# Low parts of split weights: accumulating DMAs in place of GpSimd subtractions

**Profiler page.** One profiled execution on the slowest core, in us unless ns is written; L12 is line 12 of the kernel. 1 busy time (PEld: TensorE's weight loads), 2 busy tenths in 40 slices (PEclk: granted clock), 3 DMA queues, 4 the chain that ended last, 5 costly groups with the idle time before them and its releaser, 6 DMA issues.

```text
span 385.8 us, 5532 instructions; the slowest of 8 cores (384.5 to 385.8 us)
## 1 busy us (share of the span) xinstructions
PE 322.0 (83%) x1904; PEld 314.7 (82%) x1904; DVE 311.8 (81%) x749; ACT 237.6 (62%) x356; POOL 192.2 (50%) x195
## 2 busy tenths in 40 slices
PE   0173462289999989999999899999998999999895
PEld 0173462289999979999999799999997999899895
DVE  2897687688998999999988999999889998453264
ACT  1434545557748895667669867658498575544453
POOL 0075996027995039999000289991002797920000
PEclk9995565569999999999999999999999999999999
DMA  7960006030500002395000013950000044000035
GB/s 174 312 231 0 0 2 166 1 109 2 168 2 0 0 3 83 96 323 168 0 3 0 0 42 129 317 182 2 0 2 1 3 166 169 0 2 0 1 125 209
DMA packets 8812, 30.79 MB, mean 80 GB/s; under 512 B 848, under 2 KB 2256, under 8 KB 8400
## 3 DMA queue, kind: packets, MB, share of 16 engines
q1 hardware_dynamic: 8784, 30.44, 23.4%
HBM read 17.59 MB, written 12.85 MB: 79 GB/s over the span
## 4 chain that ended last, share of the span: by engine, by line
PE 73%; DVE 14%; ACT 7%; issue 2%; DMA 2%; SPq 0%; ACTq 0%; DVEq 0%
PE conv_ps L1181 25%; PE conv_ps L1199 16%; PE conv_ps L1158 10%; PE gram_ps L1085 6%; PE conv_ps L1163 4%; PE corner_ps L1092 4%; ACT f_room L435 3%; DVE f_room L789 3%; PE gram_ps L1099 2%; DMA x_ring<-x 2%; PE gram_ps L1101 2%; DVE pieces L719 1%; DVE f_room L863 1%; ACT h L475 1%; DVE x_ring L740 1%
## 5 line engine op out<-in xcount | busy, mean ns | idle before, releaser
L343 POOL TENSOR_SCALAR x_ring<-x_ring,u_scale,u_shift 128x196 f32<-128x196 f32 x128 | 133.1, 1054 | 11.1 <-DVE f_room L789 10.7
L1181 PE MATMUL conv_ps<-f_room,w 128*128 128x364 f32 (+1 forms) x576 | 104.6, 336 | 2.7 <-DVE f_room L863 2.7
L1181 PEld LDWEIGHTS conv_ps<-f_room,w 128*128 128x128 f32 x576 | 97.9, 188 | 3.2 <-issue 3.2
L1199 PE MATMUL conv_ps<-h_parts,w 128*128 128x392 f32 x384 | 73.5, 344 | 1.4 <-DVE h_parts L888 1.4
L1199 PEld LDWEIGHTS conv_ps<-h_parts,w 128*128 128x128 f32 x384 | 67.8, 188 | 1.8 <-DVE h_parts L888 1.8
L789 DVE SCALAR_TENSOR_TENSOR f_room<-x_ring,scale,f_room 128x1568 fp32r<-128x1568 f32 (+1 forms) x36 | 60.5, 1703 | 4.7 <-ACT f_room L435 4.4
L435 ACT ACTIVATE f_room<-x_ring,scale 128x1568 fp32r<-128x1568 f32 (+1 forms) x36 | 51.2, 1454 | 13.1 <-DVE scale L775 7.7
L1158 PE MATMUL conv_ps<-f_room,w 128*128 128x392 f32 x256 | 51.4, 355 | 0.0
L330 POOL TENSOR_TENSOR u_scale<-scale,ones 128x2 f32<-128x2 f32 x8 | 6.7, 833 | 87.5 <-DVE scale L775 86.8
L1158 PEld LDWEIGHTS conv_ps<-f_room,w 128*128 128x128 f32 x256 | 48.2, 197 | 0.0
L1085 PE MATMUL gram_ps<-f_room 128*128 128x392 f32 x128 | 30.2, 384 | 18.4 <-DVE f_room L789 17.9
(11 more groups left out here) (118 smaller groups left out, 493.7 us busy)
## 6 DMA issues: line engine op xcount, KB each, us to landing
x_ring<-x SPq DMA_DIRECT2D x14, 784.0 KB, 7.3
out<-x_ring SPq DMA_DIRECT2D x14, 784.0 KB, 3.8
x_ring<-weights SPq DMA_DIRECT2D x2, 1152.0 KB, 18.0
x_ring<-x SPq DMA_DIRECT2D x4, 392.0 KB, 7.0
out<-x_ring SPq DMA_DIRECT2D x4, 392.0 KB, 2.6
x_ring<-weights SPq DMA_DIRECT2D x1, 1024.0 KB, 5.8
z<-weights SPq DMA_DIRECT2D x1, 768.0 KB, 8.8
h<-weights SPq DMA_DIRECT2D x1, 256.0 KB, 10.8
```

What stands on the lines that cost most here:

```text
L343: last = nc.gpsimd.tensor_scalar(at[:, j], at[:, j], u_scale[:, n % 2:n % 2 + 1], u_shift[:, n % 2, j:j + 1], ALU.mult, ALU.add)
L1181: last = nc.tensor.matmul(to, w2[:, w, i, k, dx * MID + m * P:dx * MID + (m + 1) * P], points_of(q, k, f)[:, i, :, GROUP * (left + dx - 1) ...
L1199: last = nc.tensor.matmul(conv_ps[bank][:, 0:2 * S], w3[:, w, (k * CJ + j) * P:(k * CJ + j + 1) * P], h2_parts[:, f, k, 2 * (pair % 2):2 * ...
```

**Old kernel.**

- time, median of 3: 388.22 us (387.85 to 389.05)
- the profiled execution: 387.58 us, its span 385.8 us on the slowest core
- TensorE busy: 322.0 us (83%)
- VectorE busy: 311.8 us (81%)
- ScalarE busy: 237.6 us (62%)
- GpSimd busy: 192.2 us (50%)
- the chain that ended last: TensorE 73%, VectorE 14%, ScalarE 7%, DMA 2%
- granted TensorE clock, core averages: 0.931 to 0.938

**Task.**

```python
# layer 0: group norm, distances between all 196 points, a damped weight map M, x + M * f
f = _gn(x).reshape(B, K, S)
sq = jnp.sum(f * f, axis=1)
G = jnp.einsum('bks,bkt->bst', f, f)
d2 = jnp.maximum(sq[:, :, None] + sq[:, None, :] - 2.0 * G, 0.0)
D_ = sqrt(d2) * dist
D = D_ / jnp.sum(D_, axis=1).reshape(B, S, 1)
...                                    # M = D @ M, repeated
x = x + M.reshape(B, 1, n, n) * feature
# layer 1: three convolutions, each (y + 1) ** 2 and a batch norm
def kerv2d(x, w, stride, padding):
    return (conv(x, w, stride, padding) + 1.0) ** 2
h = bn(kerv2d(_gn(x), w1, 1, 0), g1, b1, m1, v1)      # 1x1, 1024 -> 256
h = bn(kerv2d(h, w2, 1, 1), g2, b2, m2, v2)           # 3x3, 256 -> 256
h = bn(kerv2d(h, w3, 1, 0), g3, b3, m3, v3)           # 1x1, 256 -> 1024
return x + h + _gn(x)
```

**Change tried.** For each weight, ScalarE writes the rounded part and then, from the same raw weights, a rounded and negated copy into the place of the low part. A DMA issued by GpSimd adds the raw weights to it: w1 and w3 straight from device memory, each of the eight pieces of w2 from the on-chip tile that holds it. Whoever waited for a low part waits for its DMA to land. The sums of w2's rows stay on GpSimd.

```diff
             def w2_lo_of(i, k):
                 pool.wait_ge(w2_hi, PT * k + i + 1)
-                lows(w2[:, 1, i, k], point_of_w2(i, k), w2[:, 0, i, k], 2).then_inc(w2_lo, 1)
+                nc.gpsimd.dma_start(w2[:, 1, i, k], point_of_w2(i, k), accum_op=ALU.add).then_inc(w2_lo[k][i], 16)
 
             def w1_lo_of():
                 pool.wait_ge(w1_hi, 1)
-                for raw, at in w1_raw:
-                    last = lows(w1[:, 1, at], raw, w1[:, 0, at], raw.shape[-1] // (2 * MID))
-                last.then_inc(w1_lo, 1)
+                nc.gpsimd.dma_start(w1[:, 1], weights[:, 0:W1], accum_op=ALU.add).then_inc(w1_lo, 16)
 
             def w3_lo_of():
                 pool.wait_ge(w3_hi, 1)
-                lows(w3[:, 1], w3_raw, w3[:, 0], 4).then_inc(w3_lo, 1)
+                nc.gpsimd.dma_start(w3[:, 1], weights[:, W1 + W2:], accum_op=ALU.add).then_inc(w3_lo, 16)
...
-                nc.scalar.activation(w2[:, 0, i, k], point_of_w2(i, k), ACT.Copy).then_inc(w2_hi, 1)
+                nc.scalar.activation(w2[:, 0, i, k], point_of_w2(i, k), ACT.Copy)
+                nc.scalar.activation(w2[:, 1, i, k], point_of_w2(i, k), ACT.Copy, scale=-1.0).then_inc(w2_hi, 1)
...
-                nc.scalar.activation(w3[:, 0], w3_raw, ACT.Copy).then_inc(w3_hi, 1)
+                nc.scalar.activation(w3[:, 0], w3_raw, ACT.Copy)
+                nc.scalar.activation(w3[:, 1], w3_raw, ACT.Copy, scale=-1.0).then_inc(w3_hi, 1)
...
-                    last = nc.scalar.activation(w1[:, 0, at], raw, ACT.Copy)
+                    nc.scalar.activation(w1[:, 0, at], raw, ACT.Copy)
+                    last = nc.scalar.activation(w1[:, 1, at], raw, ACT.Copy, scale=-1.0)
                 last.then_inc(w1_hi, 1)
```

More of the change, by code:

```diff
@@ L189, in build @@
         edges_zeroed = sem("edges_zeroed")
-        w1_hi, w1_lo, w2_sums, w2_hi, w2_lo, w3_hi, w3_lo = (
-            sem(f"{what}_done") for what in ("w1_hi", "w1_lo", "w2_sums", "w2_hi", "w2_lo", "w3_hi", "w3_lo"))
+        w2_lo = [[sem(f"w2_lo_done{k}{i}") for i in range(PT)] for k in range(MC)]
+        w1_hi, w1_lo, w2_sums, w2_hi, w3_hi, w3_lo = (
+            sem(f"{what}_done") for what in ("w1_hi", "w1_lo", "w2_sums", "w2_hi", "w3_hi", "w3_lo"))
         bn_std_done = sem("bn_std_done")
@@ L286, in _ @@
                 sp.dma_start(slots[k][:, 0:W2 // MC], weights[:, at:at + W2 // MC]).then_inc(w2_loaded[k], 16)
-            sp.wait_ge(w2_lo, PT)
+            for i in range(PT):
+                sp.wait_ge(w2_lo[0][i], 16)
             load(4)
             load(5)
-            sp.wait_ge(w2_lo, 2 * PT)
+            for i in range(PT):
+                sp.wait_ge(w2_lo[1][i], 16)
             sp.dma_start(w3_raw, weights[:, W1 + W2:]).then_inc(w3_loaded, 16)
-            sp.wait_ge(w3_lo, 1)
+            sp.wait_ge(w3_lo, 16)
             load(6)
@@ L351, in zero_edges @@
             def zero_edges():
-                pool.wait_ge(w1_lo, 1)
+                pool.wait_ge(w1_lo, 16)
                 nc.gpsimd.memset(h1[:, :, 0], 0.0)
@@ L472, in square1 @@
                 if q == 0 and i == 0 and m == 0:
-                    act.wait_ge(w1_lo, 1)
+                    act.wait_ge(w1_lo, 16)
                 at = h1[:, m, 1:1 + SIDE].rearrange("p y x s -> p (y x) s")[:, :, 2 * i:2 * i + 2]
@@ L843, in points_of_rows @@
                     dve.wait_ge(edges_zeroed, 1)
-                    dve.wait_ge(w2_lo, PT + 1)
+                    for done in w2_lo:
+                        dve.wait_ge(done[0], 16)
                 if k == 0:
@@ L1149, in conv1 @@
                 if pair == 0 and m == 0:
-                    pe.wait_ge(w1_lo, 1)
+                    pe.wait_ge(w1_lo, 16)
                 after(pe, emptied[bank], uses1(q))
@@ L1170, in conv2 @@
                     if q == 0 and m == 0:
-                        pe.wait_ge(w2_lo, PT * k + i + 1)
+                        pe.wait_ge(w2_lo[k][i], 16)
                     if k == 0:
@@ L1191, in conv3 @@
                 if pair == 0 and j == 0 and 0 in inputs:
-                    pe.wait_ge(w3_lo, 1)
+                    pe.wait_ge(w3_lo, 16)
                 if 0 in inputs:
```

**Effect.** New time over old: 1.0318, so slower.

The kernel takes 400.74 us (median of 8 runs, 400.46 to 401.37) against 388.34 us before (median of 8, 387.85 to 389.05): 12.4 us more, ratio 1.0318, 95% interval 1.0307 to 1.033. The profiled execution took 400.57 us, its span is 398.8 us.

A forecast was written before the change was run, and what follows sets the result against it. The start-up chain alternating VectorE, ScalarE and TensorE was taken to set the end. Terms 1.7 + 1.1 + 1.3 + 1.9 - 5.6 = +0.4 us, plus about 1 us for the accumulating transfer's target read, gave 389.6 us, range 385.0 to 395.0.

The forecast's parts named there:

- 1 added: First weight's accumulating transfer: it also reads its target, unlike the 5.8 us load, so about 1 us more.
- The loop doesn't change, only the start-up does: Conv loop behind about 100 us keeps TensorE busy, unchanged; whatever the change moves in the start-up chain moves the end.
- VectorE gains about 5.6 us once GpSimd no longer works beside it: Start-up chain: four batch-norm steps (about 3.0 us), two scale steps (1.4), two clamps (1.2) gain about 5.6 us.
- Negated copies cost 1.7 and 1.1 us, and 1.3 us at w3: ScalarE's extra copies: 1.7 us around the centering, about 1.1 by the next weights, about 1.3 at the third weight.
- The first transfer lets the sums begin at about 32 us and end at about 38; ScalarE waits 1.9 us: First weight's 1 MB transfer starts at about 24 us; GpSimd's sums follow, delaying ScalarE's copy of 36.15 us by about 1.9.
- The DMA issues cost VectorE nothing: GpSimd's DMA issues in the start-up: the prediction had no term for any cost to VectorE.
- w3 costs 1.3 us: Ahead of the first squares: 1.92 us rounded copy doubles, load about 1 us later, 2.40 us slack; about 1.3 us paid.
- GpSimd's subtractions take about 47 us: GpSimd's work removed by the change: about 47 us of subtractions, whose worth was said to be in VectorE.

**Why the prediction was wrong.**

The forecast was 389.6 us with a range of 385.0 to 395.0; the kernel takes 400.74 us. The direction was right, the size off by a factor of about nine: 12.4 us more where 1.4 were forecast (389.6 against 388.2).

**What the main cause is.** GpSimd's program puts its own DMAs between sums that ScalarE and VectorE wait for. That costs twice: GpSimd stands still for 8.69 us until w1's DMA has landed, with ScalarE idle for 9.09 us behind it; and sums that directly follow a DMA issue run in one piece and keep VectorE's operation with two on-chip inputs out until the row is over, 7.06 us in place of 2.46. With GpSimd's sums put ahead of its DMAs, and the wait for the landing taken from them, all DMAs and copies kept, the kernel took 390.95 us, 3.2 us over the kernel before on the same chip: 9.2 of the 12.4 us came back.

The difference between the two traces, on the slowest core of each, in order of time and beside the forecast's terms (us):

| stretch | forecast | measured |
|---|---|---|
| ScalarE's first copy of w2 starts later | 1.9 | 6.1 |
| two negated copies ahead of sample 2's high part | 1.7 | 1.5 |
| VectorE's low part of sample 2 | none | 4.6 |
| from its distances to the first 1x1 convolution (copies less VectorE's gain) | 1.1 - 5.6 | -3.4 |
| from there to the 3x3 convolution (w3) | 1.3 | 2.5 |
| its first 45 products (clock) | none | 1.5 |
| sum | 0.4 (and 1 added) | 12.8 |

**The loop doesn't change, only the start-up does.** Right: from the same point in the first 3x3 convolution to the end it is 278.0 us before and 278.2 after.

**VectorE gains about 5.6 us once GpSimd no longer works beside it.** Right for the operations: the four steps of the batch-norm constants went from 0.70, 0.92, 0.93 and 0.93 to 0.17 us each, those of the scale from 0.81 and 0.92 to 0.16, the clamps from 0.76 and 0.99 to 0.32 and 0.25, 5.4 us in all. Less the negated copies of that stretch, 3.4 us of it is left between two marks of the chain, where 4.5 were forecast. The Trainium skill, in "SBUF — State Buffer", section "Who interferes with whom", says that VectorE and GpSimd hold a shared pair of ports as a lock for a whole instruction, and that the one that issues second blocks until the first is done; by that, the loser waits out one instruction, and the 0.92 us beside GpSimd's subtractions of about 1 us agree. The 7.06 and 4.72 us in these runs are waits over a whole row of GpSimd's instructions, so there the measurement goes further than that sentence.

**Negated copies cost 1.7 and 1.1 us, and 1.3 us at w3.** Right in the main: with the copies alone added to the kernel before it took 391.51 us, 3.8 us more, against 4.1 us of the sum, in which about 1 us stood for w3's later load.

**The first transfer lets the sums begin at about 32 us and end at about 38; ScalarE waits 1.9 us.** This step failed: ScalarE's copy began at 42.23 us, 6.1 us after its old 36.15, for a term of 1.9. The landing took 9.58 us from GpSimd's issue at 24.41, where the forecast allowed about 8 (and 1 added), so the sums began at 34.14. Their first two took 4.26 us in place of 1.96, beside an operation of VectorE that ran at that time (L739 at 34.82 us, 1.78 us long), and they ended at 42.2. And ScalarE stood there at 33.1 us, ahead of its old time, since VectorE worked faster beside the idle GpSimd: that early gain was lost in the wait. With the wait for the landing taken away the kernel took 396.29 us, and 3.9 us came back even with a new stall of VectorE of 4.72 us.
For a DMA issued by GpSimd, the Trainium skill, "DMA: Bandwidth & Descriptors", section "Anatomy of one DMA — SWDGE (gpsimd) path", gives 2.0 us plus bytes over 436 GB/s; an estimate by that page is 4.4 us for this 1 MB and 2.9 us for 384 KB. The trace shows 9.58 us and about 4.0 us for these accumulating ones, so the measurement decides.

**The DMA issues cost VectorE nothing.** The forecast didn't say so, but it had no term for them, and gave no reason: this is the second step that failed. VectorE's low part of sample 2 grew by 4.6 us. Moving one issue from ahead of six sums to behind them brought it from 7.06 to 2.17 us and the kernel to 395.35 us, so 4.8 of the 12.4 us came back.

**w3 costs 1.3 us.** The mechanism was right, the size wrong. The forecast's own numbers, 1.92 us for the copy and 1 for the later load against 2.40 us of slack, come to 0.5 us and not 1.3. The last piece of w2 landed in 3.96 us where GpSimd had subtracted it in 1.96, w3 is loaded only after that, and it is copied twice. TensorE's idle time ahead of the 3x3 convolution grew from 0.57 to 3.96 us, and the granted clock behind this pause fell to 0.81 of full in the next 9 us, with the first 45 products 1.5 us longer. The 1x1 convolutions themselves were 0.9 us shorter (18.8 us against 19.7), so 2.5 + 1.5 = 4.0 us stand beside a term of 1.3. That the clock would take part was not foreseen. With the negated copies alone the pause was 1.51 us on the slowest core and the 45 products took 7.92 us, so most of this came with the DMAs and not with the second copy.

**GpSimd's subtractions take about 47 us.** Wrong as a reading: the subtractions in the kernel before add up to 21.5 + 10.9 + 1.3 = 33.7 us. No term of the sum was made from it.

What the runs gave back one by one doesn't add up, since taking one loss away moved another. That the kernel with all sums ahead of the DMAs is still 3.2 us slower was not taken apart by a run of its own; its trace puts it in the pause ahead of the 3x3 convolution and the clock behind it, and no run loaded w3 earlier with the DMAs kept.

**What to carry to other kernels.**

Taking work off an engine that isn't the bottleneck was worth only what its neighbours gained, and the engine that issues the replacement still has a place in the order: look at what stands behind the issue and behind the wait for its landing, and put what others wait for ahead of both. A wait that was right for the old way (the subtraction read the raw weights on the chip) may have no reason in the new one (the DMA reads device memory). And when something ahead is freed, ask again where the next engine will be standing: slack measured in the old trace moves with it.

**What the runs showed of the hardware.**

- Sums of GpSimd directly behind a DMA issue started every 0.95 us but are recorded as 1.3 us each, and a VectorE operation beside them was held up until the whole row was over, with the DMA issues directly behind it where there were any: 7.06 to 7.08 us in three kernels for one of 1568 columns, 4.72 us for one of 2 columns, 1.72 us for a clamp that started late in the row. Without an issue directly ahead the same sums are 1 us long and the two engines take turns (2.17 us, with one sum at 2.55). Why an issue has this effect was not tested.
- An accumulating DMA of 1 MB from device memory to the chip landed 8.6 to 9.6 us after its issue in the changed kernel, a plain load of the same size in 5.6 to 6.0 us over all kernels. Of 384 KB from one on-chip tile to another it took about 4 us in the changed kernel (medians of 3.9 to 5.7 us over the others), against 2 us of GpSimd's subtraction undisturbed.
- TensorE's idle time ahead of the 3x3 convolution came with a lower granted clock behind it on most cores, and its length alone doesn't tell which. In the changed kernel the idle time was 1.79 to 4.20 us; seven cores then took 9.46 to 9.49 us for the first 45 products (0.81 of full clock over 9 us on the slowest), and one, with 2.75 us of idle time, 7.93. With all sums ahead of the DMAs it was 1.73 to 3.94 us, and seven cores took 9.48 to 10.54 us (0.62 of full clock over 9 us on the slowest). In the kernel before (0.50 to 0.64 us) and with the negated copies alone (0.48 to 1.96 us) all eight took 7.92 to 7.94 us.
